# Storing expert outputs in groups of four blocks, in a transformer layer with routed experts

### Which function is being tuned?

```python
topk_vals, topk_idx = jax.lax.top_k(logits, TOP_K)
...
h = jnp.einsum('td,edf->etf', xf, expert_w) + expert_b[:, None, :]
expert_out = jax.nn.silu(h)
combined = jnp.einsum('etf,te->tf', expert_out, full_w.reshape(-1, E)).reshape(B, S, D)
out = jnp.einsum('bsd,df->bsf', combined, proj_w) + proj_b
```

### What does the change do?

The 23 blocks of a chunk pair are stored in six groups, five of four blocks and one of three, each with one transfer: 48 transfers in all. There are still four semaphores, one for each transfer in flight. A group's transfer waits until the last block of the group is evicted in the odd chunk; in the next even chunk ScalarE waits at the first block of each group for the whole group's store. The rows in DRAM and the 512-byte runs written to them stay the same. A loop in which SyncE waited for all stores at the end is dropped; GpSimd still waits for them.

```diff
+NGR = 6
...
-            for m in range(NCH // 2 * NBK):
-                n, b = m // NBK, m % NBK
+            for m in range(NCH // 2 * NGR):
+                n, lo = m // NGR, m % NGR * 4
+                hi = min(lo + 4, NBK)
                 if m >= NEO:
                     sp.wait_ge(s_eo[m % NEO], 16 * (m // NEO))
-                sp.wait_ge(s_si, NBK * (2 * n + 1) + b + 1)
-                sp.dma_start(out=bass.AP(eo, b * 128 * D + n * 2 * EC, [[D, 128], [1, 2 * EC]]),
-                             in_=eos[:, b, :]).then_inc(s_eo[m % NEO], 16)
-            for m in range(NEO):
-                sp.wait_ge(s_eo[m], 16 * (NCH // 2 * NBK // NEO))
+                sp.wait_ge(s_si, NBK * (2 * n + 1) + hi)
+                sp.dma_start(out=bass.AP(eo, lo * 128 * D + n * 2 * EC, [[D, 128], [128 * D, hi - lo], [1, 2 * EC]]),
+                             in_=eos[:, lo:hi, :]).then_inc(s_eo[m % NEO], 16)
...
             for i in range(NEO):
-                g.wait_ge(s_eo[i], 16 * (NCH * NBK // 2 // NEO))
+                g.wait_ge(s_eo[i], 16 * (NCH * NGR // 2 // NEO))
...
-                    if n >= 2 and n % 2 == 0:
-                        m = NBK * (n // 2 - 1) + b
+                    if n >= 2 and n % 2 == 0 and b % 4 == 0:
+                        m = NGR * (n // 2 - 1) + b // 4
                         a.wait_ge(s_eo[m % NEO], 16 * (m // NEO + 1))
                     a.activation(eos[:, b, n % 2 * EC:(n % 2 + 1) * EC], PS[:, k % 4, 0:EC],
                                  AF.Silu).then_inc(s_si, 1)
```

### Where does the old version spend its time?

The page is one execution under the profiler, slowest core; times in us unless marked ns, Lnnn a source line. Parts: engine busy times, 40 slices in busy tenths (PEclk is TensorE's granted clock), DMA queues, the critical chain, the costliest instruction groups (busy, mean ns, idle before and its releaser), DMA issues.

```text
span 2177.1 us, 47073 instructions; the slowest of 8 cores (2137.1 to 2177.1 us)
## 1 busy us (share of the span) xinstructions
PE 1809.1 (83%) x17557; PEld 1205.1 (55%) x17557; DVE 927.9 (43%) x1710; ACT 944.1 (43%) x1554; POOL 194.2 (9%) x380
## 2 busy tenths in 40 slices
PE   0235799999999899999999999973598888896796
PEld 0122344444444566666666664432598888895343
DVE  0522344424401455555552213777743333342365
ACT  0100122222211799888899894344822222221222
POOL 1020000000001000000000000013211111110220
PEclk9999999999999999999999999995799999998899
DMA  7899877767542765665678993658779999997744
GB/s 139 175 162 192 160 162 163 147 165 182 114 111 63 241 214 174 237 208 169 224 226 308 245 174 117 202 181 227 214 149 186 185 184 185 187 187 214 251 174 155
DMA packets 145182, 400.18 MB, mean 184 GB/s; under 512 B 39472, under 2 KB 79664, under 8 KB 122800
## 3 DMA queue, kind: packets, MB, share of 16 engines
q0 software_dynamic: 41728, 158.91, 39.0%
q1 hardware_dynamic: 83264, 204.43, 29.0%
q10 hardware_dynamic: 19968, 33.82, 4.5%
HBM read 422.56 MB, written 117.19 MB: 248 GB/s over the span
## 4 chain that ended last, share of the span: by engine, by line
PE 61%; DMA 25%; DVE 5%; issue 3%; ACT 3%; SPq 1%; POOL 1%; another core or an unknown queue 0%; DVEq 0%; ACTq 0%; POOLq 0%
DMA eo<-eos 15%; PE p L703 10%; PE ps L693 10%; PE ps L830 10%; PE ps L822 9%; PE p L668 5%; PE ps L776 4%; PE ps L924 4%; DMA xin<-xb 4%; PE ps L975 3%; PE p L975 3%; DMA wk<-wk_t 2%; DMA ks<-kst 2%; PE p L648 1%; DMA wm_bf<-wmod 1%
## 5 line engine op out<-in xcount | busy, mean ns | idle before, releaser
L1453 ACT ACTIVATE pt<-ps,bias_g 128x1024 bf16<-128x1024 f32 x512 | 552.5, 1114 | 56.1 <-PE ps L693 52.8
L703 PEld LDWEIGHTS p<-vg,pt 128*128 128x128 bf16 x4096 | 271.8, 98 | 131.0 <-issue 24.8
L703 PE MATMUL p<-vg,pt 128*128 128x129 bf16 x4096 | 317.8, 220 | 9.4 <-DVE avs L1061 5.1
L693 PE MATMUL ps<-qu,kg 128*128 128x512 bf16 x1024 | 305.6, 380 | 7.8 <-ACT pt L1453 4.6
L776 PE MATMUL ps<-wc,xt 128*128 128x128 bf16 x3840 | 255.9, 229 | 51.3 <-ACT eos L1508 35.8
L776 PEld LDWEIGHTS ps<-wc,xt 128*128 128x128 bf16 x3840 | 243.2, 103 | 59.2 <-issue 58.8
L1340 DVE COPY wc<-wr 128x2048 bf16 x240 | 163.8, 695 | 253.5 <-PE ps L779 246.6
L1508 ACT ACTIVATE eos<-ps 128x128 bf16<-128x128 f32 x368 | 99.8, 279 | 326.2 <-PE ps L779 215.9
L822 PE MATMUL ps<-hring,wk 128*128 128x512 bf16 x768 | 172.5, 381 | 0.0
L830 PE MATMUL ps<-wv,hring 128*128 128x512 bf16 x768 | 169.2, 379 | 0.0
L668 PE MATMUL p<-hown,wq 128*128 128x512 bf16 x512 | 165.8, 383 | 1.8 <-DVE qmx L1036 1.8
(11 more groups left out here) (235 smaller groups left out, 1958.7 us busy)
## 6 DMA issues: line engine op xcount, KB each, us to landing
wmf<-wmod SPq DMA_DIRECT2D x64, 1024.0 KB, 6.2
wr<-expert_w POOLq DMA_DIRECT2D x96, 512.0 KB, 13.4
xin<-xb SPq DMA_DIRECT2D x32, 1024.0 KB, 10.6
xs<-zero SPq DMA_DIRECT2D x8, 4096.0 KB, 40.0
wm_bf<-wmod POOLq DMA_DIRECT2D x32, 512.0 KB, 15.4
wbs<-expert_w POOLq DMA_DIRECT2D x32, 512.0 KB, 7.8
wr<-wbs POOLq DMA_DIRECT2D x32, 512.0 KB, 18.5
eo<-eos SPq DMA_DIRECT2D x184, 64.0 KB, 8.9
```

Source lines behind the costliest of these rows:

```text
L693: ins = pe.matmul(PS[:, u % 2 * 2 + i, :], kgs[gg % 2][:, kc * 128:(kc + 1) * 128], qu[:, n % 8, :], start=True, stop=True)
L703: ins = pe.matmul(P[qs // 2][:, qs % 2 * 129:qs % 2 * 129 + 129], pt[:, u % 3, i * 512 + qs * 128:i * 512 + (qs + 1) * 128], vgs[gg % 2][: ...
L1453: a.activation(pt[:, u % 3, :], PS[:, u % 2 * 2:(u % 2 + 1) * 2, :], AF.Exp, bias=bias_g[:, gg % 2:gg % 2 + 1], scale=float(1.0 / np.sqrt( ...
```

### What were the times without the change?

| | before |
|---|---|
| median of runs | 2177.35 us |
| profiled execution | 2178.73 us |
| its span, slowest core (2) | 2177.1 us |
| spans of the cores | 2137.1 to 2177.1 us |
| TensorE busy | 1809.1 us (83%) |
| ScalarE busy | 944.1 us (43%) |
| chain that ended last | PE 61%, DMA 25%, of which the store `eo<-eos` 15% |
| stores `eo<-eos` | 184 of 64 KB, median 8.9 us to landing |

### What did the forecast say?

The prediction took the expert stage's store waits to be bounded by 35.8 us of TensorE waits or 31 us of free DMA time; 10 us there plus 5 us in the tail made 15 us, so 2162 us, range 2132 to 2188.

### Faster or slower?

Change in run time: -1.2%.

The changed kernel takes 2161.82 us in the median (2150.8 to 2205.38, four runs), the kernel before 2177.66 us (four runs); the ratio is 0.9884 with an interval of 0.9855 to 0.9914, about 25 us. The ratio leaves disturbed runs out, so it lies lower than the quotient of the two medians. The profiled execution took 2150.8 us.

What follows compares the result with a forecast made beforehand.

Steps and rivals of the forecast that it cites:

- both places: The expert stage, forecast to give 10 us, and the tail after its last eviction, forecast to give some 5 us.
- The bound on the stage, 31 to 36 us: Expert stage: shorter store waits can directly give at most TensorE's 35.8 us of waits, or 31 us of free DMA time.
- A third (10 us): Expert stage: share of the 31 us that deeper store queueing was to gain in gaps between weight batches, 10 us.
- the sum of 15 us: Whole kernel: 10 us from the expert stage and some 5 us from the tail, giving 2162 us.
- Depth doesn't change the rate under load, it helps in the gaps between weight batches.: Store queue, expert stage: four stores already keep it filled under load; depth helps only between weight batches, 10 us.
- One store packet for about one weight packet: DMA engines under load, expert stage: claimed sharing rate of store and weight queues, unchanged by depth; 2.3 us a store.
- The tail.: After the last eviction: the last store is issued 14.0 us later; without per-transfer latency some 5 us go.
- The strongest way to the other side: Expert stage: groups start after their fourth block, six reuses lose 2.9 us each, 17 us, about 2194 us; slower 0.22.

### Why was the prediction right?

**The main cause is the depth of the store queue, that is, the bytes issued and not yet landed (up to 1 MB in place of 256 KB).** With 184 single stores of 64 KB, but up to 1 MB of them in flight, the evictions of the expert stage took 453.3 us in the mean of the cores, against 451.2 us for the changed kernel and 466.6 us before, and the tail after them 10.6, 10.6 and 15.8 us. As a whole that kernel took 0.9938 of the time before (0.9904 to 0.9971) without any fewer transfers. With 48 transfers but only one group of 256 KB in flight the two stretches took 489.9 and 15.9 us, and the whole kernel was 1.2% slower than before. Side by side on a second chip, 48 and 184 transfers at the same depth gave 0.9961 and 0.9968 of the time before. A small part of the number of transfers isn't excluded: the intervals of these two reach about 0.35% to either side.

**The forecast was 2162 us, 15 us less than before; about 25 us less was measured (ratio 0.9884), and some 8 us on the second chip (0.9961).** The direction and both places were as forecast. The size lies between what the two comparisons gave, and is not settled better than that; that the median of the changed kernel's runs, 2161.82 us, meets the 2162 us is chance. In the means of the cores of the first two traces, 15.4 us came from the stage and 5.2 us from the tail; the first eviction started 1.5 us earlier, which nothing in the change touches. Together they are the 22 us by which the mean span fell (2152.1 to 2130.1 us).

**The bound on the stage, 31 to 36 us.** It was read from TensorE's 35.8 us of waits for evictions and from the 7.7% of DMA time that the two queues left free. It held: the stage gave back 15.4 us, half of it. A third (10 us) was given in the prediction, without a row that told the share; by the first comparison that is the term that was too small. On the second chip, where the whole gain was some 8 us, it was not; there the sum of 15 us was too large. What is left is mostly weights: in the changed kernel the weight queue has 86.9% and the store queue 10.9% of the DMA time.

**"Depth doesn't change the rate under load, it helps in the gaps between weight batches."** The second half is what the traces show. Here 1604 to 1944 us of the slowest core are cut into windows of 4 us, sorted by the weight queue's share of the DMA engines' time:

| kernel | weight queue at 85% or more | under 60% |
|---|---|---|
| before | 5.59 MB of stores in 268 us, 21 GB/s | 2.60 MB in 48 us, 54 GB/s |
| changed | 4.33 MB in 272 us, 16 GB/s | 5.56 MB in 48 us, 116 GB/s |
| single stores, 1 MB in flight | 4.34 MB in 268 us, 16 GB/s | 3.82 MB in 40 us, 96 GB/s |
| groups, one in flight | 3.17 MB in 224 us, 14 GB/s | 4.81 MB in 88 us, 55 GB/s |

On this core the gaps are as long as before (48 us), and twice as much is stored in them. Over all eight cores (340 us from 80 us after each one's first eviction) the windows under 60% came to 55 us a core before and 40 us in the changed kernel, so the gaps grow shorter, and what is stored in them rose from 2.91 to 4.57 MB. The rate in them goes mainly by the bytes in flight:

| stores in the gaps, mean of eight cores | rate |
|---|---|
| 256 KB in flight: before; one group | 53; 52 GB/s |
| 512 KB: two groups | 83 GB/s |
| 1 MB: single stores; single stores started early; changed | 97; 81; 114 GB/s |
| 1 MB, second chip: single stores; changed | 91; 98 GB/s |

Groups come out somewhat above single stores (114 against 97 GB/s, 98 against 91), so the size of a transfer may have a small part too. In the windows at 85% or more the rate was 21 GB/s before and 16 to 19 GB/s in all the others. Here are two gaps of 6 us, before (1753 to 1759 us), then changed (1716 to 1722 us), q1 being the store queue:

```profile
q1 hardware_dynamic: 1051, 0.47, 28.2%
q0 software_dynamic: 32, 0.07, 5.8%
```

```profile
q1 hardware_dynamic: 1341, 0.66, 38.3%
q0 software_dynamic: 2, 0.00, 0.3%
```

The first half was put too firmly. "One store packet for about one weight packet" is near the kernel before (12220 store-queue packets beside 13573 weight packets in the windows at 85% or more, 0.90), but it is no fixed share: in the changed kernel it is 8679 beside 13489, 0.64. Under load the stores moved no faster with more depth, but slower. It may be that less was left for these windows to store, but the kernel with one group in flight was slower there too (14 GB/s); why the share moves isn't settled.

**The tail.** Forecast were 5 us of the 14.0 us between the last eviction and the last store's issue, for a small store's fixed latency. Measured from the last eviction to the first gather it was 5.2 us in the mean of the cores, and the trace shows why: before, the DMA engines are about half busy once the projection weights are in, after, they are busy to the end. The latency was not removed, only covered: single stores with 1 MB in flight end as early (10.6 us each; on the second chip 12.2 us, against 10.2 us for the groups).

**The strongest way to the other side, a late start of each group, 2.9 us at six reuses, 17 us in all.** The count is one short: the staging tile is overwritten in seven even chunks, so at that price it would be 20 us. It didn't come. With single stores of the same depth, starting each block at once gave 0.9919 and starting by groups 0.9938 of the time before, with intervals that overlap. Some 4 us are seen, and the intervals leave room for about 12, not for 17. Why an earlier start gives no more was not tested.

**Beside the Trainium skill.** The Trainium skill, page "DMA: Bandwidth & Descriptors", section "Rules for kernel authors", says to coalesce many small transfers into one large one, since under 64 KB one pays mostly overhead. Stores of 64 KB stand just at that edge. If the rule reached them, 48 stores should beat 184; at equal depth these runs show 0.9961 against 0.9968, no difference that they resolve. The Trainium skill, page "DMA: Bandwidth & Descriptors", section "Anatomy of one DMA — SWDGE (gpsimd) path", puts a fixed cost of about 2 us on each transfer of GpSimd's path, most of it the confirmation that the data has landed. For SyncE's queue, which that section doesn't cover, the trace has a figure near it: the shortest landing of a 64 KB store was 1.6 us.

### What carries over to other kernels?

Ask how much a queue holds, not only how large its transfers are. Where completed transfers release new ones, as here, the bytes in flight went with how fast the queue drained while the weight queue paused: 53 GB/s with 256 KB, 83 GB/s with 512 KB, 81 to 114 GB/s with 1 MB. One large transfer in flight can be worse than four small ones (1.2% slower here), where the queue stood empty between one landing and the next start. Merging transfers under a fixed count of semaphores deepens the queue without saying so; to tell the two apart, let one semaphore count several small transfers, and wait for its full sum. Then read the rate of the queue in the gaps and under load apart, since the mean over the stage hides both.

### What was not expected?

- **The stalls changed their rhythm.** On the slowest core, before, ScalarE stalls 14 to 18 us for stores in each of the first six even chunks that overwrite the staging tile and 10.0 us in the last. In the changed kernel the seven stall 5.5, 19.2, 0.7, 11.9, 0.7, 17.1 and 0.7 us. In one window of 4 us just ahead of each of the three with 0.7 us (from 1714, 1822 and 1926 us) 0.80 to 0.86 MB of stores move; ahead of the other four it is at most 0.65 MB. That such a gap lets the backlog drain before the even chunk begins is likely the reason, but nothing here tests it. ScalarE's timeline in the worst of them (start, duration, idle before in brackets) has the whole stall in three waits, with four evictions back to back behind each:

```profile
1681.88 1.02 ACT L1508 ACTIVATE eos<-ps 128x128 bf16<-128x128 f32 x4 [2.95 <-DMA eo<-eos]
1691.93 0.78 ACT L1508 ACTIVATE eos<-ps 128x128 bf16<-128x128 f32 x4 [9.04 <-DMA eo<-eos]
1699.90 0.79 ACT L1508 ACTIVATE eos<-ps 128x128 bf16<-128x128 f32 x4 [7.18 <-DMA eo<-eos]
```

- **The same bytes in one piece were slower than in four:** 256 KB in flight as one group took 1.0123 of the time of 256 KB as four rolling stores, with TensorE's waits for evictions at 58.6 us in place of 33.5 us in the mean of the cores.
- **The gain depends on the chip or the day:** 0.9884 and 0.9961 for the same two kernels. On the second chip the changed kernel's evictions took 464.2 us in place of 451.2 us. Of the kernel before there is no trace from that chip, so what ate the rest is open.
